# Moving matmul operands to other distances modulo 512 bytes in SBUF

## What was changed

Unused gaps are declared before hTh, onTh, W1h, h2Th, u2h and u3h, and the 128-element chunks of hT and the heads of onT are padded to 132 and 140 elements. The copies that fill hT and onT write through three-dimensional patterns. The tiles and their instructions are otherwise the same.

The sizes that matter for the addresses, in float32 elements per partition: P is 128, D and TOK 512, PIECE 1024, IDN (the width of `tab`) 1680, H is 8 and KC is 4; 128 elements are 512 bytes. Every tile declared between two of the named ones is a multiple of 128 elements wide, except `tab` with 1680 = 13 x 128 + 16.

```diff
--- before.py
+++ after.py
@@ -50,6 +50,8 @@
 SLOTS = 4
 
 
+HT_PAD, ONT_PAD = 4, 12
+HT_GAP, ONT_GAP, W1_GAP, H2T_GAP, U2_GAP, U3_GAP = 16, 8, 56, 8, 32, 56
 COS, SIN, DEC, GAM, MASK, IDN, NCONST = 0, 512, 1024, 1040, 1552, 1680, 1808
 
 
@@ -98,8 +100,9 @@
 
         with ExitStack() as c1:
             tab = sb(c1, "tab", [P, IDN])
-            hTh = sb(c1, "hTh", [P, KC, P], F32R)
-            hTl = sb(c1, "hTl", [P, KC, P], F32R)
+            sb(c1, "hT_gap", [P, HT_GAP])
+            hTh = sb(c1, "hTh", [P, KC, P + HT_PAD], F32R)[:, :, 0:P]
+            hTl = sb(c1, "hTl", [P, KC, P + HT_PAD], F32R)[:, :, 0:P]
             xt = sb(c1, "xt", [P, D])
             qk = sb(c1, "qk", [P, 2 * H, DK])
             state = sb(c1, "state", [P, B, PAIRS * DV])
@@ -110,8 +113,10 @@
             rs = sb(c1, "rs", [P, 2 * H, DK])
             rc = sb(c1, "rc", [P, 2 * H, DK])
             x1 = sb(c1, "x1", [P, 2, D])
-            onTh = sb(c1, "onTh", [P, H, P], F32R)
-            onTl = sb(c1, "onTl", [P, H, P], F32R)
+            sb(c1, "onT_gap", [P, ONT_GAP])
+            onTh = sb(c1, "onTh", [P, H, P + ONT_PAD], F32R)[:, :, 0:P]
+            onTl = sb(c1, "onTl", [P, H, P + ONT_PAD], F32R)[:, :, 0:P]
+            sb(c1, "W1_gap", [P, W1_GAP])
             W1h = sb(c1, "W1h", [P, NP1 - KEPT, PIECE], F32R)
             W1l = sb(c1, "W1l", [P, NP1 - KEPT, PIECE], F32R)
             st = sb(c1, "st", [P, 6])
@@ -129,6 +134,7 @@
         x2t = sb(ctx, "x2t", [P, SUB, D])
         h2 = sb(ctx, "h2", [P, SUB, D])
         res = sb(ctx, "res", [P, SUB, D])
+        sb(ctx, "h2T_gap", [P, H2T_GAP])
         h2Th = sb(ctx, "h2Th", [P, KC, TOK], F32R)
         h2Tl = sb(ctx, "h2Tl", [P, KC, TOK], F32R)
         sg2 = sb(ctx, "sg2", [P, 2, TOK])
@@ -136,6 +142,7 @@
             W2h = sb(c2, "W2h", [P, 2 * (NP2 - KEPT) - FT % 2, PIECE // 2], F32R)
             W2l = sb(c2, "W2l", [P, 2 * (NP2 - KEPT) - FT % 2, PIECE // 2], F32R)
             u2 = sb(c2, "u2", [P, 2, TOK])
+            sb(c2, "u2_gap", [P, U2_GAP])
             u2h = sb(c2, "u2h", [P, 2, TOK], F32R)
             u2l = sb(c2, "u2l", [P, 2, TOK], F32R)
         with ExitStack() as c3:
@@ -144,6 +151,7 @@
             ab = sb(c3, "ab", [P, 4, TOK])
             cmp = sb(c3, "cmp", [P, 6, TOK], BF16)
             win = sb(c3, "win", [P, 4, TOK], BF16)
+            sb(c3, "u3_gap", [P, U3_GAP])
             u3h = sb(c3, "u3h", [P, 4, TOK], F32R)
             u3l = sb(c3, "u3l", [P, 4, TOK], F32R)
 
@@ -586,18 +594,18 @@
 
             def hT_round(t):
                 act.wait_ge(hT_ps, t + 1)
-                act.copy(hTh[:].rearrange("p k t -> p (k t)"), ps[:, 7]).then_inc(hT_hi, 1)
+                act.copy(hTh, ps[:, 7].rearrange("p (k t) -> p k t", k=KC)).then_inc(hT_hi, 1)
 
             def onT_round(t):
                 for j in range(2):
                     act.wait_ge(onT_ps, 2 * t + j + 1)
-                    act.copy(onTh[:, 4 * j:4 * j + 4].rearrange("p h t -> p (h t)"), ps[:, 4 + j]).then_inc(onT_hi, 1)
+                    act.copy(onTh[:, 4 * j:4 * j + 4], ps[:, 4 + j].rearrange("p (h t) -> p h t", h=4)).then_inc(onT_hi, 1)
 
             def step(t, first, last):
                 if not first:
                     for j in range(2):
                         act.wait_ge(onT_ps, 2 * t + j - 1)
-                        act.copy(onTh[:, 4 * j:4 * j + 4].rearrange("p h t -> p (h t)"), ps[:, 4 + j]).then_inc(onT_hi, 1)
+                        act.copy(onTh[:, 4 * j:4 * j + 4], ps[:, 4 + j].rearrange("p (h t) -> p h t", h=4)).then_inc(onT_hi, 1)
                 if first:
                     split_pieces(act, 8, 11, True)
                 act.wait_ge(v_ps, t + 1)
@@ -752,16 +760,15 @@
 
             def hT_rest(t):
                 dve.wait_ge(hT_hi, t + 1)
-                dve.tensor_tensor(hTl[:].rearrange("p k t -> p (k t)"), ps[:, 7],
-                                  hTh[:].rearrange("p k t -> p (k t)").bitcast(F32), ALU.subtract).then_inc(hT_lo, 1)
+                dve.tensor_tensor(hTl, ps[:, 7].rearrange("p (k t) -> p k t", k=KC), hTh.bitcast(F32),
+                                  ALU.subtract).then_inc(hT_lo, 1)
 
             def onT_rest(n):
 
                 for j in range(2):
                     dve.wait_ge(onT_hi, n - 1 + j if isinstance(n, int) else n + (j - 1))
-                    dve.tensor_tensor(onTl[:, 4 * j:4 * j + 4].rearrange("p h t -> p (h t)"), ps[:, 4 + j],
-                                      onTh[:, 4 * j:4 * j + 4].rearrange("p h t -> p (h t)").bitcast(F32),
-                                      ALU.subtract).then_inc(onT_lo, 1)
+                    dve.tensor_tensor(onTl[:, 4 * j:4 * j + 4], ps[:, 4 + j].rearrange("p (h t) -> p h t", h=4),
+                                      onTh[:, 4 * j:4 * j + 4].bitcast(F32), ALU.subtract).then_inc(onT_lo, 1)
 
             def add_residual(t, made):
 
```

## What the kernel has to compute

```python
x = x + _L0_attn_ref(_layernorm(x), ...)     # rmsnorm, q/k/v/g, rope, chunked retention, o_w, then:
...
    y = h @ gate_w                            # 512 -> 2 x 1408
    gate, y = jnp.split(y, 2, axis=-1)
    h = gate * jax.nn.sigmoid(gate) * y @ down_w
...
x = x + _L0_ffn_ref(_layernorm(x), ...)
    h = silu(x @ w_gate) * (x @ w_up)         # 512 -> 2048
    return _sparsify_2to4(h) @ w_down         # the 2 largest of each 4 are kept
```

## Baseline

| What | Value |
|---|---|
| time, median of 3 | 2809.45 us (2809.02 to 2809.84) |
| span of the profiled execution | 2807.6 us |
| TensorE matmul (PE) busy | 2782.6 us, 99%, 13,408 instructions |
| TensorE weight load (PEld) busy | 2313.1 us, 82% |
| VectorE (DVE) busy | 1297.2 us, 46% |
| ScalarE (ACT) busy | 735.4 us, 26% |
| GpSimd (POOL) busy | 176.8 us, 6% |
| share of the chain of waits that is TensorE's | 97% |
| granted TensorE clock, 100 to 800 us and 1,100 to 2,700 us | 1.00 |

### Its profile

One profiled execution on the slowest core, in us unless ns is written; L12 is line 12 of the kernel. 1 busy time (PEld: TensorE's weight loads), 2 busy tenths in 40 slices (PEclk: granted clock), 3 DMA queues, 4 the chain that ended last, 5 costly groups with the idle time before them and its releaser, 6 DMA issues.

```text
span 2807.6 us, 33628 instructions
## 1 busy us (share of the span) xinstructions
PE 2782.6 (99%) x13408; PEld 2313.1 (82%) x13408; DVE 1297.2 (46%) x1847; ACT 735.4 (26%) x1216; POOL 176.8 (6%) x304
## 2 busy tenths in 40 slices
PE   8999999999999989999999999999999999999999
PEld 6888888888888878888888888888888888888887
DVE  6544454444445443223222335555555575455444
ACT  4222222222222243222222223222222242222221
POOL 1111111111111110000000000000000000000000
PEclk9999999999999999999999999999999999999999
DMA  4000000000000141011101122221222332112101
GB/s 152 15 15 22 15 15 19 18 15 15 22 15 15 45 124 54 11 45 45 45 7 38 45 90 77 89 75 75 75 75 75 120 120 86 64 60 82 67 30 45
DMA packets 71147, 148.61 MB, mean 53 GB/s; under 512 B 4928, under 2 KB 16320, under 8 KB 67008
## 3 DMA queue, kind: packets, MB, share of 16 engines
q1 hardware_dynamic: 71104, 148.01, 15.1%
HBM read 97.66 MB, written 50.33 MB: 53 GB/s over the span
## 4 chain that ended last, share of the span: by engine, by line
PE 97%; DVE 1%; ACT 1%; DMA 0%; issue 0%; POOL 0%; DVEq 0%; ACTq 0%; POOLq 0%
PE ps L345 29%; PE ps L347 29%; PE ps L346 29%; PE ps L1110 2%; PE ps L1092 2%; PE ps L1112 2%; PE ps L1048 1%; PE ps L1119 1%; PE ps L1083 1%; PE ps L1144 1%; PE ps L1033 0%; DVE Wl L339 0%; ACT Wh L337 0%; DMA stage<-L_attn_v_w 0%; DVE h2Tl L892 0%
## 5 line engine op out<-in xcount | busy, mean ns | idle before, releaser
L345 PE MATMUL ps<-h2Th,Wh 128*128 128x512 f32 x1728 | 672.5, 389 | 1.4 <-DVE h2Tl L892 1.1
L347 PE MATMUL ps<-h2Th,Wl 128*128 128x512 f32 x1728 | 672.2, 389 | 0.0
L346 PE MATMUL ps<-h2Tl,Wh 128*128 128x512 f32 x1728 | 672.2, 389 | 0.0
L345 PEld LDWEIGHTS ps<-h2Th,Wh 128*128 128x128 f32 x1728 | 324.4, 188 | 69.7 <-DVE h2Tl L892 2.0
L347 PEld LDWEIGHTS ps<-h2Th,Wl 128*128 128x128 f32 x1728 | 324.4, 188 | 67.3
L346 PEld LDWEIGHTS ps<-h2Tl,Wh 128*128 128x128 f32 x1728 | 324.4, 188 | 67.3
L345 PE MATMUL ps<-Wh,hTh 128*128 128x512 f32 x768 | 319.6, 416 | 3.3 <-DVE hTl L755 2.2
L346 PE MATMUL ps<-Wl,hTh 128*128 128x512 f32 x768 | 304.3, 396 | 0.0
L347 PE MATMUL ps<-Wh,hTl 128*128 128x512 f32 x768 | 304.2, 396 | 0.0
L898 DVE TENSOR_TENSOR u<-ps,sg 128x512 f32<-128x512 f32 x88 | 60.9, 692 | 405.1 <-ACT sg L666 405.0
L996 DVE TENSOR_TENSOR hh<-ps,sg 128x512 f32<-128x512 f32 x128 | 88.5, 691 | 307.9 <-ACT sg L716 307.9
(11 more groups left out here) (132 smaller groups left out, 3802.6 us busy)
## 6 DMA issues: line engine op xcount, KB each, us to landing
xt<-L_attn_hidden_states SPq DMA_DIRECT2D x32, 256.0 KB, 2.7
x_dram<-rc SPq DMA_DIRECT2D x32, 256.0 KB, 2.1
x2t<-x_dram SPq DMA_DIRECT2D x8, 1024.0 KB, 5.5
res<-L_attn_hidden_states SPq DMA_DIRECT2D x8, 1024.0 KB, 5.4
y_dram<-res SPq DMA_DIRECT2D x8, 1024.0 KB, 4.3
x2t<-y_dram SPq DMA_DIRECT2D x8, 1024.0 KB, 5.5
res<-y_dram SPq DMA_DIRECT2D x8, 1024.0 KB, 5.6
xTh_dram<-h2Th SPq DMA_DIRECT2D x8, 1024.0 KB, 3.9
```

The lines of the kernel that those rows point to most:

```text
L345: pe.matmul(dst, lh, rh, start=start, stop=False)
L346: pe.matmul(dst, lh, rl, start=False, stop=False)
L347: return pe.matmul(dst, ll, rh, start=False, stop=stop)
```

## Timing with the edit

The edit cost 1.4% of the run time.

The kernel after takes 2850.17 us (median of 4 runs, 2850.04 to 2850.28) against 2809.44 us before: 1.0144 times as long, 95% interval 1.0132 to 1.0157, or 40.7 us more.

The account below looks back on a forecast made before the run. TensorE was taken to bound the whole kernel, its time being the number of matmuls times the distance between starts. From 2809.44 us, hT's 15 us and about 30 us of the rest were to go: 2,765 us, between 2,690 and 2,815.

Parts of the forecast that it names:

- the padded copies for free: Copies into the padded tiles: they move as many elements and wait behind a busy TensorE, so they cost nothing.
- what makes hT dearer than onT: Attention stage: 233.2 ns against 227.4 at equal role, width and clock; hT lies 64 bytes from its weights, onT 0.
- hT's extra 6.5 ns: Attention stage, 2,304 matmuls with hT stationary: each was to come down from 233.2 to 226.7 ns.
- 15 us for a perfect hT: Saving expected if hT's 2,304 matmuls came down to 226.7 ns, 6.5 ns less each.
- the other 8,544 matmuls: All 512-column matmuls but hT's: losing a third to a half of 13 ns saves 38 to 57 us; about 30 taken.
- The way to the other side: 8,544 matmuls leave good distance 0, lose 6.5 ns each: about 2,865 us; slower by over 0.2% had chance 0.21.
- The prediction's reason: In TensorE's matmul streams, weight load and stream read SBUF together, and the distance between the operands prices it.

## Review

### Why the prediction was wrong

2,765 us was forecast with 2,690 to 2,815 as the range, and 2,850.17 was measured. Prices below are times between the starts of two matmuls of 512 columns that follow one another; "distance" alone means how far apart the two operands of a matmul lie in SBUF.

**The main cause.** The gap ahead of h2T moved this tile 32 bytes off a distance that is a multiple of 256 bytes from its weights, and each of its 5,184 matmuls went from 226.7 to 233.3 ns. That alone makes 34 us. With nothing but this move added to the kernel before, it took 2846.77 us, 37.5 us more, of the 40.7 us; with this move alone taken out of the kernel after, it took 2819.16 us, 31.0 us less. The two differ because in these kernels a stream takes about seven matmuls to settle after it has passed from a bad distance to a good one. Added alone, h2T's bad distance makes the first starts of u2 and u3 behind it dearer, 3.5 us in all. Taken out alone, h2T itself still pays 2.8 us where it meets u2, which then stands at a bad distance. With the move made 256 bytes instead of 32 the kernel took 2809.37 us, as before.

**Right: what bounds the kernel and what the distance does.** The prediction took TensorE for the bound, the padded copies for free, and the distance for what makes hT dearer than onT. TensorE is busy for 99% of the span in both traces, the other engines are as busy as before, and the growth of the times between TensorE's starts is the whole 40.7 us. That hT's extra 6.5 ns came from where it lies, and not from its role, is shown as well: with one gap that puts hT at distance 0 the kernel took 2798.51 us, 10.8 us less than before. The estimate of 15 us for a perfect hT was too high, because the first matmuls after each group of small ones don't reach 227 ns (230 ns for ten starts).

**Wrong: that the change brings hT to the good price.** It was counted as 15 us less. The change put hT at 128 to 240 bytes, where a matmul takes 231.4 ns in the stretch that was read and 232.0 over the trace, and not 226.7; over all its starts that gave 2.8 us. Counted from the stationary operand up to the moving one, hT went from 192 bytes modulo 256 to the range of 16 to 128. In blocks that ran the distance by itself the first costs 232.9 ns and the others 229.6 to 234.2.

**Wrong, and decisive: that the other 8,544 matmuls had something to win.** Each stood 13.3 ns over its 512 columns, a third to a half of that was taken for a price of the distance, and about 30 us of the forecast came from it. It is none. Blocks at 32 distances, 16 bytes apart, found none under 226.7 ns, so those matmuls stood at the optimum already and could only lose. They lost 43.6 us instead. The 13.3 ns are there at 384 and 256 columns too, with the weights loaded anew or the same ones again, and shrink to 2.7 ns with bfloat16 operands. The distance prices up to 8 ns above them and nothing below.

**The way to the other side that was named was the true one.** It said that 0 is the good distance and every other is priced like hT's, with 2,865 us. The mechanism held and its size was 15 us too high: u3 went to 256 bytes, which is as good as 0, so its 1,488 matmuls lost 0.9 us and not about 10; hT gained 2.8 us; and h2T, u2 and onT lost 3 us less than 6.5 ns for each of their matmuls. The trace before held two prices at two distances, and the cheaper one was that of 79% of the matmuls (8,544 of 10,848). That was evidence for this side, and it was given 0.21.

**Open.** The prediction's reason, that the weight load and the stream read SBUF together and collide, is argued and not shown. What is shown is a price of the distance with a period of 256 bytes. When a matmul's own pair stood at 0 and the next weights 64 bytes off, it cost 231.3 ns, and the reverse 233.3: both relations count, and why isn't known. Nor is it known what the 13.3 ns of a float32r matmul are.

### What to carry to other kernels

Where float32r matmuls of 512 columns follow one another, read the time between two starts by product and set it beside the addresses of stationary and moving operand: here 226.7 ns was the floor and went with distances that are multiples of 256 bytes, and all but one of the others cost 3 to 8 ns more. If one product differs from its like, move that one alone (a gap of 448 bytes ahead of hT gave 10.8 us) and leave those at the floor. Before a remainder over the columns' time is counted as gain, measure it in short blocks: here 13.3 ns of it stayed at each of 32 distances and went to 2.7 only with bfloat16 operands.

### What the runs showed of the hardware

- The price over the distance (from the stationary operand up to the moving one) has a period of 256 bytes. It is lowest at 0 and at 240, that is 16 bytes short of the next 0 (226.7 and 227.1 ns), but not at 16 (231.7).
- The stream settles: after the jump from distance 240 to 256, eight times of 224 to 236 ns between starts came before it held 226.7 ns for the rest of the block. In the kernel it took seven after h2T at 32 bytes. Not every change does this: a block with both operands shifted by 64 bytes held 226.7 ns from its first matmul, right behind one at 233.3, and h2T at 256 bytes beside u2 and u3 at 0 cost nothing (2809.37 us).
- Fewer stationary columns made float32r matmuls slower at distance 0: 226.7 ns with 128, 230.0 with 64, 231.7 with 32. In bfloat16 it was 216 ns with 128 and with 64.
- A float32r matmul with 128 stationary columns takes 13.3 ns more than its moving columns at 2.4 GHz at distance 0, with 512, 384 and 256 of them; a bfloat16 one of 512 takes 2.7 ns more.
